# Making the first chunk's shifted operand with TensorE transposes instead of a DRAM round trip, in a compressed-interaction recommender tower

## The chip, the cores and the metric

The kernel runs on one core of one Trainium2 chip. The metric is device time in microseconds (us) of one launch, lower is better; a kernel's figure is the median of its timed runs. TensorE is called PE, VectorE DVE, ScalarE ACT, GpSimd POOL and SyncE SP. All arithmetic is in f32, some of it in a split form of two rounded parts.

## The reference, cut to what matters

```python
B, F, D = 1024, 39, 16                       # batch, fields, embedding width
e = stack([tbl_i[ids[:, i]] for i in range(39)], axis=1)      # 1024 x 39 x 16
h = x = e
for i, (W, b) in enumerate(zip([W0, W1, W2], [b0, b1, b2])):
    z = einsum('bfd,bgd->bfgd', x, h)        # every field times every row of h
    cur = relu(einsum('bfgd,fgl->bld', z, W) + b)
    h, direct = cur[:, :64], cur[:, 64:]     # the last layer: all 128 are direct
# sum of the directs over d, joined with dense_ctx, then 272 -> 512 -> 256 -> 1
```

In layer 0 both factors are the same x, so a product x[f] * x[g] is needed once for each unordered pair of fields; the weights of (f, g) and (g, f) are added first. The pairs are listed by the distance between the two fields, 0 to 19, on a circle of 39 fields: 20 shifts of 39 rows.

## The kernel before, in words

The batch is cut in 8 tiles of 128 rows, and each tile in 4 chunks of 4 of the 16 embedding columns. A chunk is thus 4 x 128 = 512 columns (N), and there are 32 chunks. Fields or pairs of fields lie on the partitions.

Each chunk goes through three layers. Layer 0 (`layer0`, L674) has 7 tiles of shifted products (T0 = 7) in 3 groups: tile 0 of 78 rows (R0_FIRST), and tiles 1 to 3 and 4 to 6 of 117 rows each (R0, three shifts of 39). Its product tiles are `z0`, and it accumulates in the PSUM bank `acc0`. Layers 1 and 2 (`layer12`, L684 to L696) have 10 groups each (XPAIRS), made on DVE by `z12` (L585) out of `xb`, a copy of x spread over 128 partitions in 20 column blocks, and `h1` or `h2`. Groups 2, 4, 6 and 8 are split: ACT rounds them to a high part (L451), DVE makes the low part (L591), and PE multiplies both.

The operand of layer 0 and `xb` are both rearrangements of x. For each chunk PE transposes four blocks of `rows` into the PSUM bank `dup` (`select`, L663), 117 partitions that hold x three times. ACT copies the first 39 of them to `xdup` in SBUF (`dup_copy`, L445). The SP queue stores `xdup` five times over to `x_dram` (`store_x`, L300), and once that has landed it reads `z0` back with a row shift for each tile in one transfer of 1792 KB (`shift_x`, L309), and `xb` in seven transfers (`spread_x`, L315; QUADS = 5 pieces, one for every two groups, the last in three transfers). DVE then multiplies `z0` by `dup` in place (`products0`, L574). The steady loop runs this two chunks ahead for the selection, the store and the shift (`select` in layer 2 of chunk s for chunk s + 2), and one chunk ahead for `xb`.

The first chunk has nothing to hide behind. POOL gathers the 39 tables with one indirect transfer each (`gather`, L365). ACT copies the first 30 fields of `emb` into `rows` while the other nine are still being gathered, and the last nine as soon as they have landed (`copy_rows`, L437). Then come, in this order: `select(0)`, `dup_copy(0)`, `store_x(0)`, `shift_x(0)`, the spread of `xb`, `products0(0)` and layer 0 of chunk 0 on PE, `select(1)` right behind it, `evacuate0` on ACT (two copies into `h1`, one into `dir01`; L465), and the ten groups of layer 1. `store_x(1)` and `shift_x(1)` stand on the SP queue behind the seven transfers of `xb`.

The changed functions, and those that call them:

Of the kernel before, what the change touches and what calls it, by code (L numbers as in the profile page):

```python
# [8 lines left out]
ALU = mybir.AluOpType  # L9
ACT = mybir.ActivationFunctionType  # L10


B, F, D = 1024, 39, 16
L, H = 128, 64
BT = 128
NBT = B // BT
N = 512
DQ = N // BT
# [6 lines left out]
R0 = SPT * F  # L25
T0 = -(-SHIFTS // SPT)
R0_FIRST = (SHIFTS - (T0 - 1) * SPT) * F
ROW0 = F - T0 + 1
RING = 5
XROWS = RING * F  # L30

T1 = -(-F // 2)
# [2 lines left out]
G0 = 1 + (T0 - 1) // PER0  # L35
# [28 lines left out]
EARLY = 30  # L64
# [16 lines left out]
def layer0_tiles(g):  # L81

    return [0] if g == 0 else list(range(PER0 * (g - 1) + 1, PER0 * g + 1))


def build(nc, dense_t, ids, tables, w0_fwd, w0_rev, w1, w2,
          wt1, wt2, columns, ident, x_dram, out):
    with ExitStack() as ctx:
        def sb(name, shape, dt=FP32):
            return ctx.enter_context(nc.sbuf_tensor(name, shape, dt))  # L90

        def psum(name, shape, dt=FP32):
            return ctx.enter_context(nc.psum_tensor(name, shape, dt))

        def sem(name):
            return ctx.enter_context(nc.semaphore(name))
# [20 lines left out]
        wt2_sb = sb("wt2_sb", [128, M_TOP1 // 128, M_TOP2])  # L117
        dense_sb = sb("dense_sb", [DENSE, B])

        xdup = sb("xdup", [F, N])  # L120
        z0 = sb("z0", [128, T0, N])
        xb = sb("xb", [128, T1, N])

# [3 lines left out]
        zhigh = sb("zhigh", [128, SPLIT_RING, 2, N], FP32R)  # L127
        zlow = sb("zlow", [128, SPLIT_RING, 2, N], FP32R)
        zlast = sb("zlast", [128, N], FP32R)
        w0r_sb = zfull[0:R0, 0, :, :].rearrange("p a n -> p (a n)")[:, 0:T0 * L].rearrange("p (t l) -> p t l", l=L)  # L130

        dir01 = sb("dir01", [128, 2, N])
# [14 lines left out]
        h1 = psum("h1", [128, N])  # L147
        h2 = psum("h2", [128, N])
        top = psum("top", [128, M_TOP1 // 128, BT])

        const_in = sem("const_in")
        w0_in = sem("w0_in")
# [5 lines left out]
        gathered = sem("gathered")  # L158
        early_copied = sem("early_copied")
        copied = sem("copied")  # L160
        sel_ready = sem("sel_ready")
        xdup_ready = sem("xdup_ready")
        x_stored = sem("x_stored")
# [112 lines left out]
        @block.sync  # L276
        def _(sp):
            def load_idx(bt):
                sp.dma_start(idx[:, :], ids[bass.ds(bt * BT, BT), :]).then_inc(idx_in, 16)

            load_idx(0)
            body = R0_FIRST + (T0 - 1) * R0
            sp.dma_start(w0_sb[0:R0_FIRST, 0, :], w0_fwd[0:R0_FIRST, :]).then_inc(w0_in, 16)
            sp.dma_start(w0_sb[:, 1:T0, :], w0_fwd[R0_FIRST:body, :].rearrange("(t p) l -> p t l", p=R0)).then_inc(w0_in, 16)

            sp.wait_ge(w0_zeroed, 1)
            sp.dma_start(w0r_sb[0:R0_FIRST, 0, :], w0_rev[0:R0_FIRST, :]).then_inc(w0_in, 16)
            sp.dma_start(w0r_sb[:, 1:T0 - 1, :], w0_rev[R0_FIRST:body - R0, :].rearrange("(t p) l -> p t l", p=R0)).then_inc(w0_in, 16)
            sp.dma_start(w0r_sb[F:R0, T0 - 1, :], w0_rev[body - R0 + F:body, :]).then_inc(w0_in, 16)

            def prefetch(bt):

                sp.wait_ge(gathered, gathers(bt - 1))
                load_idx(bt)

            def store_x(c, q):

                sp.wait_ge(xdup_ready, c + 1)
                dst = bass.AP(tensor=x_dram.tensor, offset=q % 2 * XROWS * N, ap=[[N, F], [F * N, RING], [1, N]])
                sp.dma_start(dst, xdup[0:F, :].unsqueeze(1).broadcast_to([F, RING, N])).then_inc(x_stored, 16)  # L300

            def shift_x(c, q, used=None):

                sp.wait_ge(x_stored, 16 * (c + 1))
                sp.sem_inc(spread_turns)
                if used:
                    sp.wait_ge(multiplied, used.count)
                src = bass.AP(tensor=x_dram.tensor, offset=(q % 2 * XROWS + ROW0) * N, ap=[[N, 128], [1, T0 * N]])
                sp.dma_start(z0[:, :, :].rearrange("p t n -> p (t n)"), src).then_inc(shifted_in, 16)  # L309

            def spread(c, q, k, p0, p1, row, t0, t1):

                src = bass.AP(tensor=x_dram.tensor, offset=(q % 2 * XROWS + row) * N,
                              ap=[[N, p1 - p0], [STEP * N, t1 - t0], [1, N]])
                sp.dma_start(xb[p0:p1, t0:t1, :], src).then_inc(xb_in[k], 16)  # L315

            def spread_x(c, q, k, used=None):

                if used:

                    sp.wait_ge(full_ready if used.split else z_ready, used.kind_count)
                if k < QUADS - 1:
                    spread(c, q, k, 0, 128, QUAD_ROW * k, 4 * k, 4 * k + 4)
                else:
                    spread(c, q, k, 0, 128, QUAD_ROW * k, 4 * k, T1 - 1)

                    spread(c, q, k, 0, H, TAIL_ROW, T1 - 1, T1)
                    spread(c, q, k, H, 128, TAIL_ROW, T1 - 1, T1)

            def step(bt, q, last):  # L330
                s = bt * CPB + q
                if q == 1 and tile_after_next(bt):
                    prefetch(bt + 2)
                if not last:
                    for k in range(QUADS):
                        if k == STORE_AT and two_more(bt, q):
                            store_x(s + 2, q)
                        if k == SHIFT_AT and two_more(bt, q):
                            shift_x(s + 2, q, used=Group(s, q, "L0", G0 - 1))
                        spread_x(s + 1, q + 1, k, used=Group(s, q, "L2", 2 * k + 1))  # L340

            prefetch(1)
            store_x(0, 0)
            shift_x(0, 0)
            sp.wait_ge(w_split, 2 + 2 * len(SPLIT))
            for k in range(QUADS):
                spread_x(0, 0, k)
            store_x(1, 1)
            shift_x(1, 1, used=Group(0, 0, "L0", G0 - 1, first=True))
            steps(sp, step)  # L350
            sp.wait_ge(top_ready[2], NBT)
            sp.dma_start(out, y_sb).then_inc(y_out, 16)
            sp.wait_ge(y_out, 16)

        @block.gpsimd
        def _(pool):
            def gather(bt, f0, f1):
                if f0 == 0:
                    pool.wait_ge(idx_in, 16 * (bt + 1))
                    wait_past(pool, copied, copies(bt) - COPIES)  # L360
                    if not isinstance(bt, int):

                        pool.sem_inc(gather_turns)
                for f in range(f0, f1):
                    pool.indirect_dma_start(  # L365
                        out=emb[:, f * D:(f + 1) * D], out_offset=None, in_=tables[f],
                        in_offset=bass.IndirectOffsetOnAxis(ap=idx[:, f:f + 1], axis=0),
                    ).then_inc(early_gathered if first_tile(bt) and f < EARLY else gathered, 16)
# [35 lines left out]
                    gather(bt + 2, *GATHER[q - 2])  # L404

            gather(0, 0, F)
            gather(1, 0, GATHER[1][1])
            steps(pool, step)

        @block.scalar  # L410
        def _(act):
# [26 lines left out]
                               emb[:, fields.start * D:fields.stop * D].rearrange("p (f d) -> p d f", d=D),  # L438
                               ACT.Copy).then_inc(done, 1)

            def dup_copy(c):

                act.wait_ge(sel_ready, c + 1)
                wait_past(act, x_stored, 16 * c)
                act.activation(xdup[:, :], dup[0:F, :], ACT.Copy).then_inc(xdup_ready, 1)  # L445

            def high_part(grp):

# [56 lines left out]

            relu(dir2[:, 0, 0:1], cols_sb[:, COL_H0:COL_H0 + 1], COL_H0)
            act.wait_ge(early_gathered, 16 * EARLY)
            for k in range(SPT):
                copy_rows(k, slice(T0 * k, EARLY), early_copied)
                if k:  # L510
                    copy_rows(k, slice(0, T0 * k), early_copied)
            act.wait_ge(gathered, gathers(0))
            for k in range(SPT):
                copy_rows(k, slice(EARLY, F))
            dup_copy(0)
            evacuate0(-1, (0, 0), first=True)
            dup_copy(1)

# [38 lines left out]
        def _(dve):  # L557
# [5 lines left out]
                              ALU.add).then_inc(w0_ready, 1)  # L563
            dve.tensor_tensor(w0_sb[:, 1:T0, :], w0_sb[:, 1:T0, :], w0r_sb[:, 1:T0, :], ALU.add).then_inc(w0_ready, 1)

            def products0(c):

                dve.wait_ge(sel_ready, c + 1)
                dve.wait_ge(shifted_in, 16 * (c + 1))
                for g in range(G0):  # L570
                    t = layer0_tiles(g)
                    rows = R0_FIRST if g == 0 else R0
                    tiles = z0[0:rows, t[0]:t[-1] + 1, :]
                    dve.tensor_tensor(tiles, tiles, dup[0:rows, :].unsqueeze(1).broadcast_to([rows, len(t), N]),  # L574
                                      ALU.mult).then_inc(z0_ready, 1)
# [50 lines left out]
            for i in range(len(SPLIT)):  # L626
                dve.wait_ge(w_split, 2 + len(SPLIT))
                dve.tensor_tensor(wlow[:, i, :, :], w_stage[:, i, :, :], whigh[:, i, :, :].bitcast(FP32),
                                  ALU.subtract).then_inc(w_split, 1)
            products0(0)  # L630

            def step(bt, q, last):
                s = bt * CPB + q
# [19 lines left out]
        def _(pe):  # L653
# [68 lines left out]
            def top_between(bt, q, phase, g):  # L722
                if not first_tile(bt) and (q, phase, g) in TOP_AT:
                    top_layer(TOP_AT.index((q, phase, g)), bt - 1)

            pe.wait_ge(early_copied, COPIES)
            select(0, 0, 0)
            pe.wait_ge(w0_ready, 2)
            pe.wait_ge(w_split, 2 + 2 * len(SPLIT))
            for g in range(G0):  # L730
# [89 lines left out]
```

## Time and profile before

| | |
|---|---|
| median of 3 runs | 1389.45 us (1388.33 to 1389.77) |
| time of the profiled execution | 1385.21 us |
| its span, first to last instruction | 1383.4 us |
| mean granted TensorE clock | 0.999 |
| PE busy | 1286.7 us (93%) |
| DVE busy | 1215.7 us (88%) |
| ACT busy | 520.1 us (38%) |
| POOL busy | 438.0 us (32%) |

The profile is of one execution, with times counted from its first instruction. The 1.8 us between the span and the time of that execution are launch and end. PE busy counts overlapping matmuls once, so that it says how long PE had something in hand, not how fast it went. A matmul in f32 appears as two instructions; a transpose appears as one.

### The profile page before, as it was taken

How to read it: one execution, taken by the hardware profiler on the slowest of the kernel's cores; microseconds unless marked ns; L12 is line 12 of the kernel's file. 1: busy time of each engine (PE TensorE's matmuls, PEld its weight loads, DVE VectorE, ACT ScalarE, POOL GpSimd, SP SyncE). 2: the span in 40 equal slices, each digit the busy share in tenths (PEclk: the TensorE clock that was granted, in tenths of full speed). 3: DMA queues.
4: the chain of work that ended last, by engine and by line, in shares of the span. 5: the costliest groups of instructions: out<-in, count | busy, mean ns of one | idle time of the engine just before them, and what ended most of it. 6: DMA issues, size and time to landing. Idle time of an engine off the chain costs nothing.

```text
span 1383.4 us, 13207 instructions
## 1 busy us (share of the span) xinstructions
PE 1286.7 (93%) x4000; PEld 713.5 (52%) x4000; DVE 1215.7 (88%) x1080; ACT 520.1 (38%) x677; POOL 438.0 (32%) x393
## 2 busy tenths in 40 slices
PE   0089999999999999999999999999999999999998
PEld 0045555555555555555555555555555555555554
DVE  1079999899999899989999899998999898998995
ACT  0123533334334353335333343343433353433332
POOL 7671024710446005540157203470054400100000
PEclk9999999999999999999999999999999999999999
DMA  6266666454666455566555456654555654553640
GB/s 140 75 219 219 217 217 196 136 189 150 209 219 204 142 192 189 167 201 216 194 166 170 163 181 218 219 165 161 185 176 189 221 205 159 182 192 129 216 153 1
DMA packets 116180, 247.04 MB, mean 179 GB/s; under 512 B 11330, under 2 KB 23603, under 8 KB 112052
## 3 DMA queue, kind: packets, MB, share of 16 engines
q1 hardware_dynamic: 99508, 240.23, 51.0%
q0 software_dynamic: 9984, 2.58, 2.2%
q10 hardware_dynamic: 6656, 3.84, 1.2%
q8 instruction: 16, 0.26, 0.1%
q14 instruction: 16, 0.13, 0.0%
HBM read 233.83 MB, written 12.78 MB: 178 GB/s over the span
## 4 chain that ended last, share of the span: by engine, by line
PE 60%; DMA 25%; issue 4%; DVE 4%; SPq 3%; POOL 3%; ACT 1%; DVEq 0%; ACTq 0%
PE acc L691 25%; DMA xb<-x_dram 18%; PE acc L674 14%; PE acc L684 8%; DMA x_dram<-xdup 6%; PE acc L687 5%; POOL emb L365 3%; DVE zlow L591 2%; SPq L315 2%; PE acc L696 1%; PE acc L695 1%; DVE z L585 1%; PE dup L663 1%; PE top L713 1%; ACT xdup L445 1%
## 5 line engine op out<-in xcount | busy, mean ns | idle before, releaser
L691 PE MATMUL acc<-z,w_sb 128*128 128x512 f32 x1408 | 659.6, 593 | 5.0 <-DVE z L585 5.0
L585 DVE TENSOR_TENSOR z<-xb,h 128x1024 f32<-128x1024 f32 x384 | 460.8, 1214 | 12.5 <-ACT h L465 10.3
L451 ACT ACTIVATE zhigh<-zfull 128x1024 fp32r<-128x1024 f32 x256 | 270.6, 1057 | 516.0 <-DVE zfull L585 508.0
L691 PEld LDWEIGHTS acc<-z,w_sb 128*128 128x128 f32 x1408 | 265.8, 189 | 226.0 <-issue 201.0
L365 POOL DMA_INDIRECT emb<-in_tbl,idx x312 | 345.5, 1108 | 106.5 <-issue 99.5
L585 DVE TENSOR_TENSOR zfull<-xb,h 128x1024 f32<-128x1024 f32 x256 | 310.7, 1214 | 58.1 <-DMA xb<-x_dram 58.1
L591 DVE TENSOR_TENSOR zlow<-zfull,zhigh 128x1024 fp32r<-128x1024 f32 x256 | 323.1, 1262 | 20.3 <-ACT zhigh L451 20.3
L684 PE MATMUL acc<-zhigh,whigh 128*128 128x512 f32 x512 | 290.0, 566 | 0.0
L674 PE MATMUL acc<-z,w_sb 117*128 117x512 f32 (+1 forms) x448 | 199.5, 596 | 13.5 <-DVE z L574 13.5
L684 PE MATMUL acc<-zhigh,wlow 128*128 128x512 f32 x512 | 201.1, 393 | 0.0
L687 PE MATMUL acc<-zlow,whigh 128*128 128x512 f32 x512 | 162.3, 398 | 19.9 <-DVE zlow L591 19.8
L374 POOL TENSOR_TENSOR sum<-sum,dir 128x512 f32<-128x512 f32 x31 | 39.6, 1278 | 430.0 <-ACT dir L465 349.0
L574 DVE TENSOR_TENSOR z<-z,dup 117x1536 f32<-117x1536 f32 (+1 forms) x96 | 128.4, 1390 | 43.3 <-DMA z<-x_dram 42.3
L374 POOL TENSOR_TENSOR sum<-dir 128x512 f32<-128x512 f32 x16 | 22.5, 1409 | 380.8 <-ACT dir L465 380.8
L674 PEld LDWEIGHTS acc<-z,w_sb 117*128 117x128 f32 (+1 forms) x448 | 85.4, 191 | 108.4 <-issue 105.9
L465 ACT ACTIVATE h<-acc,cols_sb 64x512 f32<-64x512 f32 x128 | 83.2, 650 | 146.1 <-PE acc L696 122.8
L684 PEld LDWEIGHTS acc<-zhigh,whigh 128*128 128x128 f32 x512 | 96.7, 189 | 62.6 <-issue 44.3
L684 PEld LDWEIGHTS acc<-zhigh,wlow 128*128 128x128 f32 x512 | 96.8, 189 | 61.2 <-issue 50.5
L687 PEld LDWEIGHTS acc<-zlow,whigh 128*128 128x128 f32 x512 | 93.3, 188 | 53.9 <-DVE zlow L591 34.7
L663 PE MATMUL dup<-ident_sb,rows 128*117 128x128 f32 x128 | 19.8, 278 | 56.2 <-ACT rows L437 56.2
L465 ACT ACTIVATE dir<-acc,cols_sb 64x512 f32<-64x512 f32 (+1 forms) x96 | 65.4, 682 | 13.9 <-PE acc L696 12.3
L462 ACT ACTIVATE zlast<-z 128x512 fp32r<-128x512 f32 x64 | 40.3, 629 | 59.2 <-DVE z L585 59.2
(56 smaller groups left out, 368.1 us busy)
## 6 DMA issues: line engine op xcount, KB each, us to landing
xb<-x_dram SPq DMA_DIRECT2D x128, 1024.0 KB, 5.6
z<-x_dram SPq DMA_DIRECT2D x32, 1792.0 KB, 9.7
xb<-x_dram SPq DMA_DIRECT2D x32, 768.0 KB, 9.8
x_dram<-xdup SPq DMA_DIRECT2D x32, 390.0 KB
xb<-x_dram SPq DMA_DIRECT2D x64, 128.0 KB, 10.5
emb<-in_tbl,idx POOLq DMA_INDIRECT x312, 2.7
w_sb<-in_w ACTq DMA_DIRECT2D x10, 128.0 KB, 4.3
xb<-in_w ACTq DMA_DIRECT2D x8, 128.0 KB, 4.5
```

Of the source, the lines that this page charges most:

```text
L365: pool.indirect_dma_start(out=emb[:, f * D:(f + 1) * D], out_offset=None, in_=tables[f], in_offset=bass.IndirectOffsetOnAxis(ap=idx[:, f:f ...
L374: pool.tensor_tensor(total[:, :], direct[:, 0, :] if q == 1 else total[:, :], direct[:, q % 2, :], ALU.add).then_inc(done, 1)
L451: act.activation(zhigh[:, grp.slot, :, :], zfull[:, grp.wait_slot, :, :], ACT.Copy).then_inc(high_ready, 1)
L462: act.activation(zlast[:, :], z[:, grp.slot, 1, :], ACT.Copy).then_inc(last_high, 1)
L465: return act.activation(dst, src, ACT.Relu, bias=cols_sb[rows, col:col + 1])
L574: dve.tensor_tensor(tiles, tiles, dup[0:rows, :].unsqueeze(1).broadcast_to([rows, len(t), N]), ALU.mult).then_inc(z0_ready, 1)
L585: dve.tensor_tensor(dst, xb[:, 2 * g:2 * g + 2, :], h[:, :].unsqueeze(1).broadcast_to([128, 2, N]), ALU.mult).then_inc(ready, 1)
L591: dve.tensor_tensor(zlow[:, grp.slot, :, :], zfull[:, grp.wait_slot, :, :], zhigh[:, grp.slot, :, :].bitcast(FP32), ALU.subtract).then_inc ...
L674: ins = pe.matmul(acc0[:, :], w0_sb[0:rows, t, :], z0[0:rows, t, :], start=(g == 0), stop=(g == G0 - 1 and i == len(layer0_tiles(g)) - 1))
L684: pe.matmul(acc, part[:, k, i, :], zhigh[:, grp.slot, i, :], start=False, stop=False)
L687: ins = pe.matmul(acc, whigh[:, k, i, :], zlow[:, grp.slot, i, :], start=False, stop=False)
L691: ins = pe.matmul(acc, w12_sb[:, WHOLE.index((layer, g)), i, :], z[:, grp.slot, i, :], start=(g == 0 and i == 0), stop=False)
```

## The change

The operand of layer 0 for chunk 0, and only for chunk 0, no longer comes through `x_dram`. ACT writes the four embedding columns of that chunk as a list of the 39 fields repeated four times (`cyclic`, 128 partitions x 4 x 4 x 39, laid over the first two slots of `z`): four copies for the first 30 fields, and four for the last nine. PE transposes a window of 117 consecutive entries of the list, one entry further for each tile, into one of five PSUM banks that are idle then (`shifted`: `acc1`, `acc2`, `h2`, `h1`, `top`): four transposes for each of 7 tiles. DVE multiplies each bank by `xdup`, which for this chunk holds all 117 rows, into `z0`. `x_dram` is still stored, since `xb` comes from it.

```diff
@@ declarations
+CYCLES = 4
-        xdup = sb("xdup", [F, N])
+        xdup = sb("xdup", [R0, N])
+        cyclic = z[:, 0:2, :, :].rearrange("p s t n -> p (s t n)")[:, 0:DQ * CYCLES * F].rearrange(
+            "p (d c f) -> p d c f", d=DQ, c=CYCLES)
+        shifted = (acc1, acc2, h2, h1, top[:, :, :].rearrange("p m b -> p (m b)"))
@@ SP
             prefetch(1)
             store_x(0, 0)
-            shift_x(0, 0)
+            sp.wait_ge(x_stored, 16)
             sp.wait_ge(w_split, 2 + 2 * len(SPLIT))
@@ POOL
             gather(0, 0, F)
+            pool.wait_ge(cyclic_made, CYCLES)
             gather(1, 0, GATHER[1][1])
@@ ACT
-            def dup_copy(c):
+            def copy_cyclic(f0, f1, done):
+                src = emb[:, f0 * D:f1 * D].rearrange("p (f d) -> p d f", d=D)[:, 0:DQ, :]
+                for c in range(CYCLES):
+                    act.activation(cyclic[:, :, c, f0:f1], src, ACT.Copy).then_inc(done, 1)
+            def dup_copy(c, rows=F):
...
-                act.activation(xdup[:, :], dup[0:F, :], ACT.Copy).then_inc(xdup_ready, 1)
+                act.activation(xdup[0:rows, :], dup[0:rows, :], ACT.Copy).then_inc(xdup_ready, 1)
...
             act.wait_ge(early_gathered, 16 * EARLY)
+            copy_cyclic(0, EARLY, early_cyclic)
             for k in range(SPT):
...
                 copy_rows(k, slice(EARLY, F))
-            dup_copy(0)
+            copy_cyclic(EARLY, F, cyclic_made)
+            dup_copy(0, R0)
@@ DVE
+            def first_products0():
+                dve.wait_ge(xdup_ready, 1)
+                for g in range(G0):
+                    for t in layer0_tiles(g):
+                        rows = R0_FIRST if g == 0 else R0
+                        dve.wait_ge(shift_made, t + 1)
+                        ins = dve.tensor_tensor(z0[0:rows, t, :], shifted[t % len(shifted)][0:rows, :], xdup[0:rows, :], ALU.mult)
+                        if t == layer0_tiles(g)[-1]:
+                            ins.then_inc(z0_ready, 1)
             def products0(c):
...
-                dve.wait_ge(shifted_in, 16 * (c + 1))
+                dve.wait_ge(shifted_in, 16 * c)
...
-            products0(0)
+            first_products0()
@@ PE
+            def shift(t):
+                if t >= len(shifted):
+                    pe.wait_ge(z0_ready, 1 if t == len(shifted) else 2)
+                for i in range(DQ):
+                    fields = cyclic[:, i, :, :].rearrange("p c f -> p (c f)")[:, ROW0 + t:ROW0 + t + R0]
+                    ins = pe.transpose(shifted[t % len(shifted)][0:R0, i * BT:(i + 1) * BT], fields, ident_sb[:, :])
+                ins.then_inc(shift_made, 1)
+            pe.wait_ge(early_cyclic, CYCLES)
+            pe.wait_ge(cyclic_made, CYCLES)
             pe.wait_ge(early_copied, COPIES)
             select(0, 0, 0)
+            for t in range(T0):
+                shift(t)
             pe.wait_ge(w0_ready, 2)
             pe.wait_ge(w_split, 2 + 2 * len(SPLIT))
             for g in range(G0):
                 layer0(0, g, first=True)
```

## Rows read from the trace of the kernel before

**Rows 1.** Chain that ended last, 0 to 110 us: start, us, what.

```profile
54.92 1.12 ACT rows L437 x3
56.17 1.19 PE dup L663 x4
57.38 0.60 ACT xdup L445
58.00 4.45 DMA x_dram<-xdup
62.54 7.34 DMA z<-x_dram
...
70.80 8.10 PE acc L674 x14
...
80.28 1.23 DVE z L585
...
99.55 6.01 PE acc L674 x14
```

**Rows 2.** Busy time by stretch, one chunk: us, PE, PEld, DVE, ACT, POOL, PEclk, DMA share, GB/s.

```profile
138.10:177.00 38.90, 38.41 (x115) 20.97 (x115) 37.39 (x34) 18.51 (x23) 2.90 (x2) 1.00 0.56 193
```

**Rows 3.** Groups by line and form, 42 to 82 us: busy, mean ns of one, idle before.

```profile
L437 ACT ACTIVATE rows<-emb 128x144 f32<-128x144 f32 x3 | 1.1, 433 | 8.3 <-DMA emb<-in_tbl,idx 8.3
...
L574 DVE TENSOR_TENSOR z<-z,dup 78x512 f32<-78x512 f32 x1 | 0.7, 682 | 42.3 <-DMA z<-x_dram 42.3
...
L437 ACT ACTIVATE rows<-emb 128x112 f32<-128x112 f32 x1 | 0.4, 374 | 0.0
```

**Rows 4.** Timeline of PE in narrow windows, four transposes of `select`, twice: start, us.

```profile
56.17 0.53 PE L663 MATMUL dup<-ident_sb,rows 128*117 128x128 f32 x1 [56.17 <-ACT rows L437]
56.50 0.63 PE L663 MATMUL dup<-ident_sb,rows 128*117 128x128 f32 x2
56.72 0.63 PE L663 MATMUL dup<-ident_sb,rows 128*117 128x128 f32 x2
...
78.73 0.60 PE L663 MATMUL dup<-ident_sb,rows 128*117 128x128 f32 x4
78.84 0.49 PE L663 MATMUL dup<-ident_sb,rows 128*117 128x128 f32 x3
```

**Rows 5.** Busy time by stretch, columns as in rows 2.

```profile
70.80:72.50 1.70, 1.70 (x2) 0.60 (x3) 1.70 (x2) 0.00 (x0) 1.40 (x2) 1.00 1.06 376
...
81.00:82.00 1.00, 0.44 (x1) 0.44 (x2) 1.00 (x2) 0.58 (x1) 0.69 (x2) 0.67 1.06 371
...
83.00:84.00 1.00, 1.00 (x2) 0.34 (x1) 1.00 (x2) 0.20 (x1) 0.79 (x1) 0.50 1.04 226
84.00:85.00 1.00, 1.00 (x3) 0.39 (x2) 1.00 (x2) 0.86 (x1) 0.70 (x2) 0.62 0.84 277
```

**Rows 6.** SP's transfers of 64.61 to 86.22 us: issue; KB, us to landing.

```profile
64.61 4.30 SPq L315 DMA_DIRECT2D xb<-x_dram  x1
xb<-x_dram SPq DMA_DIRECT2D x1, 1024.0 KB, 16.8
...
81.60 0.33 SPq L300 DMA_DIRECT2D x_dram<-xdup  x1
86.22 0.34 SPq L309 DMA_DIRECT2D z<-x_dram  x1
...
z<-x_dram SPq DMA_DIRECT2D x1, 1792.0 KB, 6.9
```

**Rows 7.** Timeline of DVE, then of PE, layer 1 of chunk 0: start, us.

```profile
88.21 1.21 DVE L585 TENSOR_TENSOR zfull<-xb,h 128x1024 f32<-128x1024 f32 x1
...
96.98 4.01 DVE L574 TENSOR_TENSOR z<-z,dup 78x512 f32<-78x512 f32 x3
...
99.39 1.02 PE L674 MATMUL acc<-z,w_sb 78*128 78x512 f32 x2
```

**Rows 8.** Timeline of POOL, its first gather for tile 1.

```profile
56.96 0.94 POOL L365 DMA_INDIRECT emb<-in_tbl,idx  x1 [3.50 <-DMA idx<-in_ids]
```

More of the change, by code:

```diff
@@ L160, in build @@
         copied = sem("copied")
+        early_cyclic = sem("early_cyclic")
+        cyclic_made = sem("cyclic_made")
+        shift_made = sem("shift_made")
         sel_ready = sem("sel_ready")
```

## The prediction

> **What bounds the kernel now.** I read the chain of waits first. In its first 56 us it is POOL's 39 gathers, whose last one releases ACT at 54.92. Then single steps follow one another with nothing beside them until layer 1 of chunk 0 begins on DVE at 80.28 [rows 1]. The two largest are transfers: 4.45 us to store x and 7.34 us to read z0 back. The reader is to see that PE, which carries the chain afterwards, does 1.2 us of work between 54.92 and 70.80.
>
> Then I read one chunk of the steady loop by stretches. Of 38.90 us PE is busy for 38.41 and DVE for 37.39 [rows 2]. So the middle is full, each chunk starts when the one before lets it, and nothing there refers to the clock on the wall. What is taken off ahead of chunk 0 should reach the end of the span whole, unless something with a time of its own (a transfer already queued, the clock of TensorE) comes between. The rest of the reading looks for these. The interval that the change must be read against is 54.92 to 80.28.
>
> **The change, part by part.**
>
> *Last nine fields, four more copies on ACT.* They stand between the copies of rows and PE's first wait, so they delay the select, xdup, the store and everything behind. A copy of 144 elements takes 433 ns and one of 112 takes 374 [rows 3], 1.84 ns an element. 36 elements (4 x 9) come to 374 - 76 x 1.84 = 234 ns. Three copies of 433 took 1.12 [rows 1], so 0.09 of each overlaps the next: 0.14 a copy, 0.57 in all. Without overlap they take 0.94. I take 0.75, as the line is stretched beyond its shortest row. The four copies of the first 30 fields run in ACT's idle time ahead of the last gather (8.3 us [rows 3]) and cost nothing; without that cover they would cost some 1.2.
>
> *Removed: the wait for z0.* Before, the select began at 56.17 and layer 0 at 70.80 [rows 1]. Both DMA steps leave this path. The store stays on the path to xb.
>
> *Added: 28 transposes on PE.* After a long idle time the second and third transposes of select start at 56.50 and 56.72, 0.22 apart; warm ones start 0.11 apart, 78.73 and 78.84 [rows 4]. I take 0.213 and 0.107, a factor of two. The granted clock printed for the first is 1.00, but two layer-0 instructions took 1.70 us at 70.80, 0.85 each, where the steady loop has 14 in 6.01, 0.43 each [rows 1, 5]; so by durations PE works at its lower level (1.2 GHz) after the long idle time, whatever the column says. 28 x 0.213 = 5.96 us. The first four end issuing at 56.17 + 0.33 + 3 x 0.213 = 57.14, so the 28 are through at 63.1, plus the 0.75 of delay: 63.85. At the upper level throughout it would be 3.0 us.
>
> *Added: seven products on DVE for three.* A product of 512 columns takes 0.68 [rows 3]; seven are 4.8, less than PE's four transposes a tile (0.85 x 7). So DVE follows PE and trails by one product. It may read the first bank at about 58.9, after xdup (57.98 + 0.75 = 58.73). The fifth bank wait (tile 5 for tile 0's product) is long past; tile 6 waits for tile 3's product, which is there 0.7 us after tile 3's bank, as long as PE needs for tile 4: nothing lost. Last product at 64.8, and PE wants it only after four tiles of layer 0.
>
> *Layer 0, unchanged in work.* Before it took 8.10 us; in the steady loop the same 14 instructions take 6.01 [rows 1]. The 2.1 between goes, but for a tenth or two of waiting for products, to the lower clock level after idling. Does PE come out of 28 transposes at full clock? No row shows it. Bounds: 8.10 if transposes do not raise the clock, 6.01 if they do. I take 8.10 by the nearest row, for it is the one layer 0 in the trace whose work before it was an idle stretch and transposes alone. They were four there and ended 13 us earlier, so the row is near but weak: this is the open term, and both ends are kept.
>
> The Trainium skill's page "TensorE: Matmul & The Clock Gate", Part 4, says that the full clock does not engage for transpose mode, since such work does not count as PE being busy in the same way. No run here shows it yet. By that rule the sum takes 8.10; without it 6.01, and the late transposes are faster too.
>
> *Sum.* Layer 0 ends at 63.85 + 8.10 = 71.95, against 78.90 before: 6.95 earlier. The evacuation and the start of layer 1 follow at the same distance (80.28 - 78.90), and so would the rest. Predicted gain 7.0 us: 1383.4 goes to 1376.4 in the span, 1385.2 to 1378.2 for that execution, and the median 1389.45 to 1382.4.
>
> *Does xb come in time?* Its transfers now wait only for the store, 0.75 later, but stand behind nothing: z0's 1792 KB at 376 GB/s [rows 5] are 4.8 us. So each piece lands some 4.1 earlier. Piece 3 (groups 6 and 7) landed at 64.61 + 16.8 = 81.4, now 77.3; it is wanted at 88.21 - 7.0 = 81.2 [rows 6, 7]. It is the one whose issue took 4.30 us, so the full queue is in this figure. Hidden.
>
> *Does z0 of chunk 1 come in time?* Store 1 was issued at 81.60, landed at 86.2, and z0 was there at 86.22 + 6.9 = 93.1, 3.9 before DVE wanted it at 96.98 [rows 6, 7]. Now the store is issued at 74.6. With its 4.6 us it lands at 79.2; but if it has to stand behind xb all the way, it comes only those 4.1 earlier, at 82.1, and z0 at 89.0. I take the latter. Wanted at 90.0: hidden with 1 us to spare, and PE itself wants layer 0 only at 99.39 - 7.0 = 92.4 [rows 7].
>
> *POOL's new wait.* Gathers for tile 1 are queued behind it. They began at 56.96 by waiting for idx [rows 8]; the last cyclic copy is there at 56.8. Nothing. If it came a microsecond late, the gathers would end by then so much later, and ACT wants them only two chunks on.
>
> **The rivals.**
>
> *Transposes do raise the clock.* Layer 0 lost 2.1 us at half speed [rows 1], so the lower level lasted some 4.2. Counted from the select, 56.9 + 4.2 = 61.1. By then 15 of the 28 are done; the other 13, at 0.107, are held to DVE's pace (tile 6 waits for tile 3's product, at 62.2), through at 62.65, and layer 0 takes 6.0: end at 68.65, 10.25 earlier. Then z0 of chunk 1 (89.0) comes after DVE wants it (86.7), and the first product 0.65 after PE wants it (99.39 - 10.25 = 89.1). Left 9.6: 1379.9. For it: 5 us of unbroken work of PE, longer than what brought the clock up at layer 0. Against it: that work was of matmuls, not of transposes. The page cited above speaks against it too.
>
> *The clock does not fall before layer 1.* PE idles from 79.33 [rows 4] until the last 0.44 of 81 to 82, and then works at the clock 0.50. Over the stretches of 81 to 85, 0.33 + 0.50 + 0.50 + 0.38 = 1.7 us is lost [rows 5] (82 to 83 reads as the next). The same gap stays; if it happens not to bring the clock down, 1.7 more is gained: 1380.7 on the forecast, 1378.2 on the rival above.
>
> *The gain is given back later.* DVE is idle only 1.5 us a chunk [rows 2] and the transfers have their own times. If layer 1 of chunk 0 were set by the landing of xb, the gain would sink to that of the transfers alone, 4.1: 1385.3. It decides once piece 3 lands 3.9 us after my estimate. For it: the transfers keep their order and rate. Against it: that margin.
>
> *Slower.* Each transpose takes a weight load of 117 columns of its own; if they do not overlap, each lasts what the first one does, 0.53 [rows 4], and 28 take 14.8 for 5.96: 8.9 more, 1391.3. It decides at 0.213 + 7.0 / 28 = 0.46 us each. Against it: the second to fourth transposes were 0.22 apart.
>
> **How the numbers follow.** Forecast as summed, give or take a microsecond, 0.51; clock raised by transposes 0.28; a clock that stays up before layer 1 on either 0.08; given back in part 0.06; no gain to speak of 0.03; slower 0.03. The range goes from 1378.0 (both clock rivals, a little over) to 1384.8 (most of the way to the gain given back); the bounds of the ACT copies, 0.2 us either way, are inside. About 0.2%, 2.8 us, is what a measurement of this kernel can tell from no change: faster beyond that 0.93, within 0.04, slower 0.03.
>
> **What would show it.** In the profile of the changed kernel: four ACT copies of 36 elements ending near 56.8; 28 transposes from about 57.9, 0.21 apart to the last (at 0.11 from the middle on if the clock rises); first layer-0 matmul near 63.9, the first four or more of them 0.85 apart (0.43 in the rival); layer 1's first product near 73.3; no DVE wait for z<-x_dram at chunk 1. The prediction is wrong if the transposes are over 0.3 apart, if layer 0 takes 6 us, or if a DMA wait shows up in layer 1 of chunk 0.

## The result, and the profile after

The changed kernel takes 1379.69 us (median of 4 runs, 1378.6 to 1382.68) against 1389.41 before (4 runs, 1388.33 to 1389.77). The ratio is 0.9935 with a 95% interval of 0.9917 to 0.9953: 9.0 us faster, between 6.5 and 11.5; the two medians are 9.7 apart. The forecast was 1382.4, and its rival, in which the transposes raise TensorE's clock, 1379.9.

The profiled execution of the changed kernel has a span of 1380.9 us, only 2.5 less than the 1383.4 of before. So the two spans don't tell what the change did, and I compare the kernels stretch by stretch, from the last gather on. First the chain of waits of the kernel after, 40 to 185 us, answering to [rows 1]:

```profile
54.66 1.11 ACT rows L446 x3
55.77 0.61 ACT z L454 x4
...
56.58 1.19 PE dup L691 x4
57.79 0.61 ACT xdup L460
58.42 4.47 DMA x_dram<-xdup
62.91 0.39 SPq L323
...
71.21 11.17 DMA x_dram<-xdup
...
82.47 6.79 DMA z<-x_dram
...
89.95 1.75 DVE z L602
...
91.75 5.42 PE acc L702 x12
```

The reader is to see which path the chain takes. It does not go through the transposes or layer 0 of chunk 0 at all. It goes from the store of chunk 0 to SP's issues of `xb` (L323), then to the store of chunk 1, which took 11.17 us to land where its own length is 4.5, then to the read of z0 for chunk 1, and only there it meets PE. The z0 transfer for chunk 0, 7.34 us in [rows 1], is gone, and the time is now held by transfers that are queued one behind the other.

What PE and DVE did in between stands in the timeline of the same execution (start, us, and what the engine waited for before it):

```profile
57.55 1.91 PE L760 MATMUL acc<-ident_sb,z 128*117 128x128 f32 x8
...
59.26 1.30 PE L760 MATMUL h<-ident_sb,z 128*117 128x128 f32 x8
...
60.39 0.60 PE L760 MATMUL top<-ident_sb,z 128*117 128x128 f32 x4
...
62.03 6.17 PE L702 MATMUL acc<-z,w_sb 78*128 78x512 f32 x14
...
69.60 2.35 DVE L613 TENSOR_TENSOR z<-xb,h 128x1024 f32<-128x1024 f32 x2 [6.37 <-ACT h L480]
...
70.88 3.70 PE L719 MATMUL acc<-z,w_sb 128*128 128x512 f32 x8 [2.23 <-DVE z L613]
...
74.79 1.22 DVE L613 TENSOR_TENSOR zfull<-xb,h 128x1024 f32<-128x1024 f32 x1 [0.57 <-DMA xb<-x_dram]
...
89.35 4.01 DVE L602 TENSOR_TENSOR z<-z,dup 78x512 f32<-78x512 f32 x3 [2.35 <-DMA z<-x_dram]
```

Eight transposes take 1.91 at first, 0.21 from one to the next (seven steps, and 0.42 for the last); four take 0.60 at 60.39, 0.11 apart, the warm figure of [rows 4]. PE did nothing but transposes until then; the clock rose within the eight that start at 59.26. Layer 0 follows and takes 6.17 for its 14 instructions, where it took 8.10. Layer 1 starts at 69.60 where it started at 80.28, 10.7 earlier. Then come two waits that the kernel before did not have in chunk 0: 0.57 for piece 2 of xb, and 2.35 for z0 of chunk 1. The second comes again in both other profiles of this kernel, the first in neither.

To follow the lead through the chunks I use one instruction in each layer, ACT's rounding of its last operand (`zlast`). In layer 1 of chunk 3, before and after:

```profile
L462 ACT ACTIVATE zlast<-z x1: 631/631/631, 211.6 to 211.6; 128x512 fp32r<-128x512 f32 x1
```

```profile
L477 ACT ACTIVATE zlast<-z x1: 630/630/630, 204.1 to 204.1; 128x512 fp32r<-128x512 f32 x1
```

The lead is 9.9 us in layer 1 of chunk 0 (95.1 against 85.2), 7.7 in its layer 2 (115.8 and 108.1), and 7.5 in chunk 3. It stays between 7.1 and 8.3 as far as chunk 24. This execution then lost 2.6 us in one place, at 1097.94, where DVE waited 4.19 for xb and PE came out at a clock of 0.66 for 5 us, and at the end PE had a clock of 0.50 from 1374 to 1376, where it was 1.00 in the last 8 us before. The two other profiles of the changed kernel keep their lead at that place (they have 5.9 and 7.7 left in chunk 31, this one 4.0).

### The profile page after: what moved, and what is told of

Same layout as the page of the kernel before. It is cut to its first block, busy times and chain, and to the rows that moved or that the text cites. A ratio compares the mean times of both kernels' runs of the same rounds, so it can differ in the third digit from the quotient of the medians.

```text
span 1380.9 us, 13275 instructions
## 1 busy us (share of the span) xinstructions
PE 1293.2 (94%) x4028; PEld 719.0 (52%) x4028; DVE 1216.3 (88%) x1084; ACT 522.1 (38%) x685; POOL 441.0 (32%) x393
## 4 chain that ended last, share of the span: by engine, by line
PE 53%; DMA 31%; issue 4%; SPq 4%; DVE 4%; POOL 3%; ACT 2%; DVEq 0%; ACTq 0%
DMA xb<-x_dram 22%; PE acc L719 22%; PE acc L702 13%; DMA x_dram<-xdup 8%; PE acc L712 6%; PE acc L715 5%; SPq L323 3%; POOL emb L373 3%; DVE zlow L619 2%; PE acc L724 1%; PE acc L723 1%; PE dup L691 1%; ACT xdup L460 1%; DVE z L613 1%; PE top L741 1%
## 5 line engine op out<-in xcount | busy, mean ns | idle before, releaser
L702 PEld LDWEIGHTS acc<-z,w_sb 117*128 117x128 f32 (+1 forms) x448 | 84.6, 189 | 95.1 <-issue 92.5
L602 DVE TENSOR_TENSOR z<-z,dup 117x1536 f32<-117x1536 f32 (+1 forms) x93 | 124.4, 1390 | 3.3 <-DMA z<-x_dram 2.4
```

The lines of the kernel that those rows point to most:

```text
L702: ins = pe.matmul(acc0[:, :], w0_sb[0:rows, t, :], z0[0:rows, t, :], start=(g == 0), stop=(g == G0 - 1 and i == len(layer0_tiles(g)) - 1))
```

## The experiments

"Lead" below is how much earlier than in the profiled execution of before `zlast` comes in layer 1 of chunk 3. The last gather does not end at the same moment in each execution (ACT starts on the last nine fields between 53.88 and 55.53), so the lead is also given counted from there: lead plus ACT's start less 54.92. For the changed kernel that is 7.5 + 54.66 - 54.92 = 7.2. The fifth column is the plain lead at the same instruction of chunk 24; there the changed kernel has 7.2. Ratios are to the kernel before on the same chip.

| run | ratio (95% interval) | lead | from the last gather | lead, chunk 24 |
|---|---|---|---|---|
| changed kernel, second time | 0.9933 (0.9921 to 0.9945) | 7.3 | 7.5 | 6.7 |
| changed kernel, third time | 0.9933 (0.9917 to 0.9949) | 7.7 | 7.9 | 7.8 |
| transposes done twice | 0.9958 (0.9945 to 0.9971) | 5.4 | 5.3 | 2.4 |
| z0 transfer kept | 0.998 (0.9969 to 0.9992) | 3.1 | 3.7 | 1.1 |
| before, with 96 idle transposes | 1.0015 (1.0004 to 1.0027) | -0.2 | 0.1 | -4.3 |
| select first | 0.9917 (0.9901 to 0.9933) | 9.3 | 8.3 | 6.7 |
| select first, again | 0.9916 (0.9901 to 0.9931) | 8.2 | 8.5 | 6.8 |
| store 1 between | 0.9954 (0.9941 to 0.9967) | 4.7 | 4.6 | 1.0 |
| select first, store 1 between | 0.9952 (0.9936 to 0.9967) | 4.3 | 4.9 | 0.7 |
| store 1 on ACT's queue | 0.9922 (0.9908 to 0.9935) | 8.3 | 8.5 | 5.5 |
| select first, store 1 on ACT's queue | 0.9921 (0.9906 to 0.9937) | 8.1 | 8.2 | 7.0 |
| before, second profile | 1.0003 (0.9991 to 1.0016) | -0.3 | -0.3 | -3.3 |

The lead of chunk 3 says what the start of the kernel gained. Between chunk 3 and chunk 24 the executions drift apart for reasons of their own: the second profile of before, with nothing edited, falls 3.0 behind the first there. So the last column is no measure of an edit, and a difference of a few tenths in the others is not one either (7.2, 7.5 and 7.9 for one and the same kernel).

**The changed kernel again**, nothing edited.

> The changed kernel once more, for a median on the same chip as the other runs. Theory Q (what is left of the gain is set by the transfer queue: xb of chunk 0, then store 1, then z0 of chunk 1, each behind the other): DVE waits again for piece 2 of xb in layer 1 of chunk 0 (0.6 us) and for z0 of chunk 1 (2.4 us), the lead over the kernel before is 10.7 us at the first product of layer 1 and 7.5 from chunk 1 on. Theory P (the path through PE and its clock alone sets the gain; the two waits were this one execution's): no wait for z0 over 1 us, and a lead of 10 us or more to the end. Median expected 1379 to 1380 by both, since the runs shown have it.

The wait for z0 is there again (2.35 us), and the lead is 10.2 in layer 1 of chunk 0 and 7.3 in chunk 3. The wait for piece 2 of xb is not, so that it was the first execution's own. Its median was 1381.49. Theory P, by which the path through PE alone sets the gain, is out as it was put: the wait is over 1 us, and the lead is not 10 to the end. A third run, beside two others below:

> The changed kernel a third time, so that the two runs beside it can be read on the same chip. Expected by all: 0.993 of the kernel before, a lead of 7 to 7.5 us in chunks 3 to 6.

1378.94 against 1388.72, and it brought a case that I could not have made. Here the clock did fall before layer 1, as before the change. The stretches of this execution (us, then PE busy and so on, the granted clock third from the end):

```profile
72.00:74.00 2.00, 1.97 (x3) 0.92 (x4) 2.00 (x2) 0.05 (x1) 1.39 (x3) 0.65 1.07 371
74.00:76.00 2.00, 2.00 (x4) 0.75 (x3) 2.00 (x3) 1.06 (x1) 1.63 (x2) 0.50 1.04 366
```

PE lost 2 x 0.35 + 2 x 0.50 = 1.7 us there, and the lead is no smaller for it: 7.9 from the last gather, against 7.2 and 7.5 in the two executions in which the clock stayed up. The wait for z0 was 1.4 in place of 2.3. What the clock took, the queue would have taken anyway.

**The transposes done twice.** Doubles the cost of the new work on PE and moves no transfer ahead of the store of chunk 1.

```diff
-                for i in range(DQ):
+                for i in [*range(DQ), *range(DQ)]:
                     fields = cyclic...
```

> Each of the 28 transposes of the shifted operand is done twice; the second writes the same values again. Layer 0 of chunk 0 should start some 3.0 us later (28 x 0.107), at about 65.0. Theory Q: that fills the time in which DVE waited for the queue, 0.6 + 2.4 us, so the end moves by 0 to 1 us: median 1380 to 1381. Theory P: the end moves by the whole 3.0: 1382.7.

Layer 0 starts at 65.37 instead of 62.03, layer 1 at 72.94 instead of 69.60: 3.3 later. DVE's row for z0 of chunk 1:

```profile
89.76 4.01 DVE L602 TENSOR_TENSOR z<-z,dup 78x512 f32<-78x512 f32 x3 [0.16 <-DMA z<-x_dram]
```

The 3.3 have shrunk to 0.4 at this row, since the wait went from 2.35 to 0.16, as theory Q expects. But the lead in chunk 3 is 2 us smaller than the changed kernel's, and the median, 1384.65, is 3.2 above that of the first repeat on the same chip: in the medians the whole 3.0 of theory P arrived. In this execution the clock fell before layer 1 (0.82 and 0.76 over 72 to 80), so that PE reached layer 2 of chunk 0 1.06 later (98.06 for 97.00) although DVE was only 0.4 late. The rest came through transfers that start from PE's work: the store of chunk 2 was issued 1.05 later (105.85 for 104.80), and DVE then waited 2.70 for xb of chunk 1, to 124.49, where the changed kernel waited 1.08, to 122.45. So 2.0 of the 3.3 were back one chunk later. Q expected the end to move by 0 to 1 and is wrong here, by the lead and by the median: once the wait is used up, PE is next, and there is not 3 us of room.

**The z0 transfer kept.** Keeps the new path, and gives the old traffic back.

```diff
             sp.wait_ge(x_stored, 16)
+            sp.wait_ge(w0_ready, 2)
+            src = bass.AP(tensor=x_dram.tensor, offset=ROW0 * N, ap=[[N, 128], [1, T0 * N]])
+            sp.dma_start(zfull[:, :, :, :].rearrange("p a b n -> p (a b n)")[:, 0:T0 * N], src).then_inc(shifted_in, 16)
...
             first_products0()
+            dve.wait_ge(shifted_in, 16)
```

> The changed kernel, but the transfer of 1792 KB that used to bring z0 for chunk 0 is still issued at its old place ahead of xb, into a buffer that nobody reads; DVE waits for it before layer 1. It keeps the shorter path through PE and gives back the earlier landing of xb. Theory Q: xb, store 1 and z0 of chunk 1 all land 4.8 us later, DVE waits for xb from the first groups and for z0 until about 94.1, and of the 7.5 us some 2.7 stay: median 1384 to 1385. Theory P: layer 1 of chunk 0 waits a little for its first pieces (3 to 4 us at most, as piece 0 lands near 73.7), which is then caught up in part: 1382 or less.

Timeline of DVE and of SP:

```profile
74.01 2.35 DVE L616 TENSOR_TENSOR z<-xb,h 128x1024 f32<-128x1024 f32 x2 [9.70 <-DMA xb<-x_dram]
...
76.09 0.56 SPq L308 DMA_DIRECT2D x_dram<-xdup  x1
87.46 0.35 SPq L317 DMA_DIRECT2D z<-x_dram  x1
```

Layer 0 is within 0.2 us as early as in the changed kernel, counted from the last gather (0.87 later in this execution), but layer 1 stands for 3.3 us more (9.70 for 6.37) and begins only with piece 0 of xb, and z0 of chunk 1 is issued at 87.46, 5.0 after the changed kernel's 82.47, 4.1 counted from the last gather. Of the lead of 7.2 to 7.9, 3.7 is left, some half. In the medians on this chip less is left: 1387.86 against 1390.43 is 2.6, where the changed kernel has 8.9 (the 12 runs of this one spread from 1383.15 to 1390.7). So half of the gain or more is not the shorter path alone but 1792 KB that xb no longer stands behind. Q expected 2.7 of it to stay, P over 8.

**Before, with 96 idle transposes** between the select and layer 0 of chunk 0, where PE waited anyway; nobody reads what they write.

```diff
             select(0, 0, 0)
+            for j in range(24):
+                for i in range(DQ):
+                    pe.transpose(acc1[0:R0, i * BT:(i + 1) * BT],
+                                 rows[:, i, :, :].rearrange("p k f -> p (k f)"), ident_sb[:, :])
             pe.wait_ge(w0_ready, 2)
```

> The kernel before with 96 transposes that nobody reads put on PE between the select and layer 0 of chunk 0, in the time in which PE waited for z0. They do nothing but keep PE in work from 57 to about 69.5. If transposes raise the clock (theory R, by the trace of the changed kernel): their spacing goes from 0.21 to 0.11 some 4 us after the start, layer 0 takes 6.0 us in place of 8.1, and the end is 2.1 us earlier, a median of 1387.3. If something else raised it there (theory S, such as the accident of the moment): spacing 0.21 to the end, they last 20 us, and layer 0 starts 7 us late and slow: 1396.

Timeline of PE:

```profile
57.48 12.97 PE L730 MATMUL acc<-ident_sb,rows 128*117 128x128 f32 x96
...
70.96 1.10 PE L674 MATMUL acc<-z,w_sb 78*128 78x512 f32 x2 [0.51 <-DVE z L574]
...
72.53 5.42 PE L674 MATMUL acc<-z,w_sb 117*128 117x512 f32 x12 [0.48 <-DVE z L574]
...
80.62 3.70 PE L691 MATMUL acc<-z,w_sb 128*128 128x512 f32 x8 [2.23 <-DVE z L585]
```

96 transposes take 12.97. At 0.213 they would take 20.4, at 0.107 10.3: by this estimate some 70 of them ran at the upper level. Theory R holds: transposes alone raise the clock. Layer 0 is then through in 7.0 us in place of 8.1 (not 6.0: DVE makes its products no faster and is waited for twice), and layer 1 starts 0.93 earlier. That is what the fast clock was worth here, and it does not last: the lead is 0.9 in chunk 0, 0.3 in layer 1 of chunk 2, -0.2 in chunk 3. The median is 1391.92 against 1390.43: none of the 2.1 that I expected, and by the interval of the ratio, 1.0004 to 1.0027, if anything a little slower. Where the 0.9 went is not shown. From chunk 1 to chunk 3 this execution loses 1.0 (0.8 to -0.2), and the second profile of the kernel before, with nothing edited, loses 0.8 over the same stretch (0.5 to -0.3), so that 0.9 at the start is within what executions lose anyway.

**Select first.** PE waits for the cyclic list after the select in place of ahead of it.

```diff
-            pe.wait_ge(early_cyclic, CYCLES)
-            pe.wait_ge(cyclic_made, CYCLES)
             pe.wait_ge(early_copied, COPIES)
             select(0, 0, 0)
+            pe.wait_ge(early_cyclic, CYCLES)
+            pe.wait_ge(cyclic_made, CYCLES)
```

> The changed kernel, with PE's waits for the cyclic list moved behind the select of chunk 0, so that the four short copies on ACT (0.7 us) run beside the four transposes of the select. Select, store 0, xb, store 1 and z0 of chunk 1 all come some 0.6 us earlier. Theory Q (the queue of transfers sets the end) and theory P (the path through PE sets it) both expect the lead to grow by 0.6, from 7.4 to 8.0 us in the first ten chunks, since both start from the select: median 0.6 under the changed kernel's 1381.5 on this chip. If it does not come, what is early in chunk 0 is lost again to something that keeps its own time, which neither theory has.

> The select ahead of the waits for the list, again. In its first run the lead was 9.3 us in chunk 3 where 8.0 was expected, and part of it came from an earlier last gather. Theory Q: counted from the last gather, the transfers start 0.7 us earlier and so does the rest: a lead of 8.0 plus whatever the last gather is early or late, 0.6 to 0.8 us under the run above. Theory N (the first run's surplus was noise and the copies were hidden anyway): the same as the run above.

The select came 1.26 after ACT's start on the last fields in the second run (56.52 less 55.26), against 1.92 in the changed kernel: the 0.66 of the four short copies is off the path. Counted from the last gather the lead is 8.3 and 8.5, against 7.2, 7.5 and 7.9: 0.9 more on the average, near the 0.6 to 0.8 of theory Q, but the three of the changed kernel differ by 0.7 among themselves. In the medians the second run had 1376.53 beside the changed kernel's 1378.94, and both runs have a ratio of 0.992; each interval overlaps that of the changed kernel, and in chunk 24 the surplus is not there (6.7 and 6.8 against 7.2, 6.7 and 7.8). A small gain is likely, not shown; theory N isn't excluded. In the first run the clock fell before layer 1 (0.50 from 72 to 74) and DVE waited 1.49 for z0; in the second it stayed up and DVE waited longer, with nothing gained:

```profile
88.97 4.01 DVE L602 TENSOR_TENSOR z<-z,dup 78x512 f32<-78x512 f32 x3 [2.79 <-DMA z<-x_dram]
```

**Store 1 between pieces 2 and 3 of xb.**

```diff
             for k in range(QUADS):
+                if k == STORE_AT:
+                    store_x(1, 1)
                 spread_x(0, 0, k)
-            store_x(1, 1)
```

> The changed kernel, with store 1 put between pieces 2 and 3 of xb on the SP queue, as the steady loop has it, instead of behind all of them. SP then waits for xdup of chunk 1 (70.9) before it issues pieces 3 and 4; the three pieces ahead keep the transfer engines busy until about 73. Theory Q: store 1 lands near 76 in place of 82.4, z0 of chunk 1 near 86.5 in place of 89.3, so the wait of 2.4 us on DVE goes, unless pieces 3 and 4 come later than they are wanted (77.5 and 80.9); the lead at layer 2 of chunk 0 is 9.5 instead of 7.7, and 1.5 to 2 of that stays: median 1379.5 to 1380. Theory P: no difference.

Timeline of SP, then of DVE:

```profile
71.00 0.32 SPq L308 DMA_DIRECT2D x_dram<-xdup  x1
71.37 5.58 SPq L323 DMA_DIRECT2D xb<-x_dram  x4
77.08 0.50 SPq L317 DMA_DIRECT2D z<-x_dram  x1
```

```profile
80.95 1.22 DVE L614 TENSOR_TENSOR zfull<-xb,h 128x1024 f32<-128x1024 f32 x1 [3.25 <-DMA xb<-x_dram]
...
85.23 1.22 DVE L614 TENSOR_TENSOR zfull<-xb,h 128x1024 f32<-128x1024 f32 x1 [0.79 <-DMA xb<-x_dram]
```

The wait for z0 is gone, as expected. But piece 3 is issued at 71.37 and took 9.6 us to land, and DVE waits 3.25 for it and 0.79 for piece 4. The lead falls to 4.6 from the last gather, and the median was 1385.34. I had named the condition and judged it wrongly: a transfer issued at 71.4 is not there at 77.5. The same with the select first:

> Both edits: the select ahead of the waits for the list, and store 1 between pieces 2 and 3 of xb. Theory Q: 0.6 + 1.5 to 2, so a lead of 9.5 to 10 us in the early chunks and a median of 1379. Theory P: 0.6 alone, 1380.9.

4.9 and 1385.73: neither theory's figure, and the same cause (waits of 5.8 for xb up to 130 us).

**Store 1 on ACT's queue**, behind the copy that makes its source.

```diff
             for k in range(QUADS):
                 spread_x(0, 0, k)
-            store_x(1, 1)
...
             dup_copy(1)
+            act.wait_ge(xdup_ready, 2)
+            dst = bass.AP(tensor=x_dram.tensor, offset=XROWS * N, ap=[[N, F], [F * N, RING], [1, N]])
+            act.dma_start(dst, xdup[0:F, :].unsqueeze(1).broadcast_to([F, RING, N])).then_inc(x_stored, 16)
```

> The changed kernel, with store 1 issued from the ACT queue, right behind the copy that makes xdup for chunk 1. It then stands behind nothing, and shares the transfer engines with xb. Theory Q: it lands near 76, z0 of chunk 1 stands behind xb alone and lands near 86.5; as in the run with the store between: wait for z0 gone, 1.5 to 2 us gained, 1379.5 to 1380; if the engines serve all in the order of issue whatever the queue, it lands at 82 as before and nothing changes. Theory P: no difference either way.

Timeline, ACT's issue and then SP's:

```profile
71.36 0.59 ACTq L536 DMA_DIRECT2D x_dram<-xdup  x1
```

```profile
78.87 0.34 SPq L317 DMA_DIRECT2D z<-x_dram  x1
```

The store is issued at 71.36, as before, and z0 of chunk 1 at 78.87 and not 82.47. It landed in 7.5 us and not in 11.2. The wait for z0 is gone; waits for xb of 2.9 in all up to 130 us came in its place (1.3 to 1.7 in the changed kernel), among them 0.32 and 0.54 for late pieces of xb in chunk 0 (at 78.37 and 82.40), where the changed kernel has none after piece 2: the store seems to take its share out of xb's time. The lead is 8.5 from the last gather, 1 us more than the changed kernel, where I expected 1.5 to 2; the median was 1380.48, with a ratio (0.9922) that is not told apart from the changed kernel's 0.9933.

> Both edits that helped: the select ahead of the waits for the list, and store 1 issued from the ACT queue. Theory Q: 0.7 us for the first and 1.0 for the second (the queue then gives the time back to xb: the wait for z0 goes, some 2 us of waits for pieces 2 to 4 come): a lead of some 9 us in chunks 3 to 6, 1.7 us under the changed kernel. If the two only move the same wait about: 8.3, as the better one alone.

8.2 and 1377.84, no more than either edit alone. The two move the same wait about: the transfers that chunk 0 and chunk 1 need have come no nearer together.

**Before, a second profile**, nothing edited.

> The kernel before, profiled a second time, to see how far the execution shown first stands for the others. Theory Q needs nothing of it. If that execution ran its steady part faster than is usual, this one starts as it did (first product of layer 1 near 80.3, both waits of chunk 0 as before) and falls behind it by 2 to 5 us between chunk 5 and the end. If the two agree to the end within 1 us, the difference between the lead in the traces (7.5) and that of the medians (9 to 10) is not explained by it.

It starts as the first one did (layer 1 at 79.97), is level in chunk 3 (-0.3), 1.6 us behind in chunk 18 and 4.6 behind in chunk 30; its span is 1390.8 where the first had 1383.4. The waits of DVE in the first, then in the second:

```profile
DVE zfull L585 <- DMA xb<-x_dram: 58.1, 30, 3.7
```

```profile
DVE zfull L585 <- DMA xb<-x_dram: 63.1, 30, 4.0
```

5.0 us more are waits for xb in the steady part, which answers to the 4.7 by which it is behind in chunk 31. The other 2.7 come at the very end: PE had a clock of 0.50 from 1382 to 1388, where the first profile had 1.00 in its last 8 us. So the execution that I predicted from was a lucky one in both (its 1385.21 us are 3.1 below the fastest of the four timed runs beside the result), and the two spans, 1383.4 and 1380.9, made the change look like 2.5 us.

## Why the prediction was right, and where not

*Direction and range* were right, and the measured 1379.7 is in 1378.0 to 1384.8. The likeliest case, 1382.4, was 2.7 us short, and two of the prediction's own signs of being wrong came: layer 0 took 6 us, and a DMA wait showed up in layer 1 of chunk 0 (though in one execution of three). Where z0 of chunk 1 was to cause no wait, it caused 2.35. (The six chances add up to 0.99.) The rival's 1379.9 is near the median, but that is luck in good part: its clock step came true, and it let 9.6 through where the traces show 7.2 to 7.9.

*The middle hands on what is saved ahead of it.* This held within 0.6 us for the changed kernel: leads of 7.5, 7.3 and 7.7 in chunk 3, 7.2, 6.7 and 7.8 in chunk 24. But it isn't PE and DVE alone that carry it, as I had it. The chain of the kernel before shows this in the stretch of one chunk, and again from 190.81 and from 229.65:

```profile
151.97 4.36 DMA x_dram<-xdup
...
157.26 1.01 SPq L315
...
158.31 10.88 DMA xb<-x_dram
...
170.35 1.23 DVE zlow L591
```

DVE waits 30 times for xb, 1.9 us on the average, in the first profile of before, and 31 times, 2.0, in the changed kernel. The store starts from PE's select, so the loop through the transfers has no time of its own either and hands the lead on; but what it costs differs from one execution to the next.

*Cyclic copies.* 0.75 taken, 0.67 measured (1.92 from ACT's start to the select, for 1.25), and shown to be on the path by the run with the select first.

*28 transposes.* 0.213 apart at the lower level, as taken. The last left PE at 62.0 and not at 63.85, since about half of them ran at 0.11.

*Layer 0 at 8.10.* This is the step that failed: "I take 8.10 by the nearest row". It took 6.17. The nearest row was of four transposes that ended 13 us earlier, and it carried a chance of 0.51. The rule that I cited beside it, from the Trainium skill's page "TensorE: Matmul & The Clock Gate", Part 4, that transpose work does not engage the full clock, does not hold for these f32 transposes: they went from 0.21 to 0.11 apart with nothing but transposes on PE, and 96 of them did the same in the kernel before. The measurement decides. Layer 0 ended at 68.2, 10.7 us earlier and not 6.95; the rival had 10.25.

*The clock before layer 1* stayed up in the first profile of the changed kernel and fell in the third. I priced that at 1.7 us of the end. In the changed kernel it is worth nothing: what PE won or lost there came out in the length of the wait for z0. Only where that wait was used up, in the run with the transposes done twice, did PE's lateness go through.

*xb in time.* Taken as hidden with 3.9 us to spare for piece 3, at the forecast's start of layer 1. At the real start, 3.7 us earlier, piece 2 was 0.57 late, once in three executions.

*z0 of chunk 1.* "It comes only those 4.1 earlier, at 82.1, and z0 at 89.0": store 1 landed at 82.4 and DVE had z0 at 89.35. The sum was right to 0.4 us. In the forecast this was hidden; in the rival it was late by 2.3, of which I let only 0.65 reach the end, as what PE waits. That was wrong. PE waited 1.1 in layer 0 of chunk 1, and its lead was 8.4 in layer 2 of chunk 0 and 7.6 from chunk 2 on, the lead of DVE after its wait: 2.3 of 9.9 us were lost. The lateness of DVE went through whole.

So the gain in the early chunks, 7.2 to 7.9 us, is close to the 7.0 that I added up, but by luck: two errors met. The path through PE gained 10.7, and the transfers let 7.5 of it pass. The run that keeps the z0 transfer shows the share: 3.7 for the path alone (2.6 by the medians), the rest for the place in the queue.

*What stays open.* The medians differ by 9 to 10 us, and the lead in the early chunks is 7.2 to 7.9. The spans of the three profiles of the changed kernel (1380.9, 1380.3, 1377.1) average 7.7 less than the two of before (1383.4, 1390.8), which fits the lead, but the two of before are 7.4 apart. How much an execution loses to xb in the steady part differs by some 5 us from one to the next, and what the clock does at the end by up to 2.7; whether the changed kernel loses less there on average is not settled by three profiles of it and two of before.

## What to carry to other kernels

When a transfer is taken off a path, look at what else stands in its queue: here half of the gain or more came from what moved up behind it, and the new limit was a store that waited 11.2 us for 4.5 us of its own work. Add the path up to the first operand that comes by the same queue in the next stage, and let a late engine pass its whole delay on unless a row shows room behind it. Before believing a difference of two spans, compare the kernels at one instruction of each stage.

## What the runs showed of the hardware

- f32 transposes alone bring TensorE from 1.2 to 2.4 GHz: the spacing fell from 0.213 to 0.11 us partway through 28 of them in the changed kernel, and 96 took 12.97 us in the kernel before (20.4 at 0.213), in both with no matmul ahead of them in the execution.
- The same gap of 2.23 us in PE's work between the transposes behind layer 0 and layer 1 brought the clock down in some executions (0.50 in two profiles of the kernel before, in the third of the changed kernel) and not in others (1.00 in its first two).
- The same store of 390 KB landed 11.2 us after its issue behind xb on SP's queue (some 10.7 and 9.9 in the other two profiles of the changed kernel), 7.5 and 7.7 on ACT's queue beside xb, and 4.5 where nothing stood ahead of it.
- The end of the last of 39 gathers moved by 1.7 us from one execution to the next (53.88 to 55.53 for ACT's start), a fifth of what was to be measured.
- The clock in the last microseconds, where PE works in short pieces, was 1.00 in one profile of the kernel before and 0.50 for 6 us in the other, which cost 2.7 us.
